# Attention in blocks of 16 queries and 8 heads, denominators by a TensorE product with ones, and one piece for the router's second choices

### Which function is being tuned?

```python
h = layernorm(x) * (1 + ca) + sa
q, k, v = heads(h @ Wq + bq), heads(h @ Wk + bk), heads(h @ Wv + bv)
scores = where(abs(i - j) <= half, q @ k.T / sqrt(8), -1e30)
attn = softmax(scores) @ v                 # per head
x = x + ga * ((attn @ W_o) @ Wfc + bfc)
h = layernorm(x) * (1 + cb) + sb
score = relu(h @ rw1 + rb1) @ rw2 + rb2    # router, top 2 of 8
out = sum over the two experts e of gate[e] * (relu(h @ W1[e] + b1[e]) @ W2[e] + b2[e])
x = x + gb * out
```

### What does the change do?

A block of scores is now 16 queries of 8 heads by 136 keys (SPAN = 16 + 120), so that a group holds two neighbouring blocks of 16 queries, for both halves of the heads. The row sums are no longer accumulated by ScalarE nor spread by products: TensorE multiplies the transposed exponentials by a block of ones (ones_h) as well as by the values, into the next 128 columns of pO, and VectorE takes the reciprocal of those and multiplies. Scores 1 stand behind the projection instead of ahead of it, the products of a tile begin before its last group is transposed, and normalise ends VectorE's step. In the step FIRST the order is a special one: there the second choices are made and placed in one piece, and two products without use (NFILL) stand behind it. The masks are kept for three kinds of tile instead of eight.

```diff
@@ -21,7 +21,10 @@
 HG = 4
+NH8 = H // 2
 QB = 32
+QT = 16
+QN = P // QT
 WIN = QB + 2 * HALO
...
@@ -31,7 +34,7 @@
 EDGE = HALO - MAX_W // 2
-SPAN = WIN - 2 * EDGE
+SPAN = QT + 2 * (HALO - EDGE)
 BANK = 512
...
@@ -199,10 +202,10 @@
         qT = sb("qT", [P, T], F32, attn)
-        masks = sb("masks", [P, TPB, 4 * SPAN], BF16, attn)
-        qbd = [sb(f"qbd{u}", [P, 2, 4, 4 * QB], F32, attn) for u in range(RING)]
+        masks = sb("masks", [P, 3, QN * SPAN], BF16, attn)
+        qbd = [sb(f"qbd{u}", [P, QN, NH8 * QT], F32, attn) for u in range(RING)]
         vrep = [sb(f"vrep{u}", [P, SB, D], F32, attn) for u in range(RING)]
-        pr = sb("pr", [P, HG, 4 * WIN], F32, attn)
+        pr = sb("pr", [P, 2, QN * WIN], F32, attn)
         hn = hn2[0:2]
...
@@ -332,9 +329,9 @@
                 for a in range(2):
-                    e.tensor_tensor(qbd[u][:, a, :, :].rearrange("p q (h t) -> p q h t", h=4),
-                                    qT[:, bass.ds(t * P, P)].rearrange("p (q a t) -> p q a t", q=4, a=1).broadcast_to([P, 4, 4, QB]),
-                                    strided(eqd[:, a, :], 0, [[0, 4], [1, 4], [0, QB]]), ALU.mult).then_inc(p_qb.sem, 1)
+                    e.tensor_tensor(qbd[u][:, 4 * a:4 * a + 4, :].rearrange("p q (h t) -> p q h t", h=NH8),
+                                    qT[:, bass.ds(t * P + 4 * a * QT, 4 * QT)].rearrange("p (q a t) -> p q a t", q=4, a=1).broadcast_to([P, 4, NH8, QT]),
+                                    strided(eqd[:, :], 0, [[0, 4], [1, NH8], [0, QT]]), ALU.mult).then_inc(p_qb.sem, 1)
 
...
@@ -579,23 +573,22 @@
+                e.tensor_scalar(eqh[:, :], cf[:, 0:4], pf[:, 0:1], None, ALU.is_equal).then_inc(p_con, 1)
+                e.tensor_scalar(ones_h[:, :].rearrange("p (h d) -> p h d", h=4), strided(cf[:, :], 0, [[1, 4], [0, HD]]),
+                                pf[:, 0:1], None, ALU.is_equal).then_inc(p_con, 1)
...
@@ -839,7 +830,7 @@
             FIRST = NT // 2 + 2
-            SECOND = FIRST + 4
+            NFILL = 2
             SENT = (2, 3, 3, 3, 3, 2, 3, 3, 3, 1, 1, 1, 2, 2)
...
@@ -848,13 +839,11 @@
 
-                a, x = gi // 2, gi % 2 * 2
-                return [(a + 2 * n, x + f, n * BANK + f * SPAN) for n in range(2) for f in range(2)]
+                return [(n, 2 * gi + f, n * BANK + f * SPAN) for n in range(2) for f in range(2)]
 
...
 
-                a, x = gi // 2, gi % 2 * 2
-                return t[:, :, :].rearrange("p (n a) w -> p n a w", a=2)[:, :, a, x * WIN:(x + 2) * WIN]
+                return t[:, :, 2 * gi * WIN:2 * (gi + 1) * WIN]
 
...
@@ -883,32 +872,32 @@
                 if 0 in blocks:
-                    v_tr.wait(e, i, u, back=1)
+                    v_tr.wait(e, i, u, 3, back=1)
                     p_vb.wait(e, i, u)
                     v_o.wait(e, i, u, back=1)
+                if 3 in blocks:
+                    v_tr.wait(e, i, u, back=1)
                 for n in blocks:
...
                     values = vbd[(j - 1 + n // SB) % RING]
+
+                    def part(hg):
+                        return strided(prT[w][:, hg // 2, 0:1], 2 * WIN * lo + (n - lo) * QB + hg % 2 * QT,
+                                       [[2 * WIN - QB, hi - lo + 1], [WIN, 2], [1, QT]])
+
                     for hg in range(HG):
-                        mm = e.matmul(pO[32 * hg:32 * hg + 32, lo * QB:(hi + 1) * QB], values[:, n % SB, 32 * hg:32 * hg + 32],
-                                      strided(prT[w][:, hg, 0:1], n * QB + lo * (WIN - QB), [[WIN - QB, hi - lo + 1], [1, QB]]),
-                                      start=n == 0, stop=n == KBLK - 1, skip_group_check=True)
+                        e.matmul(pO[32 * hg:32 * hg + 32, lo * QB:(hi + 1) * QB], values[:, n % SB, 32 * hg:32 * hg + 32],
+                                 part(hg), start=n == 0, stop=n == KBLK - 1, skip_group_check=True)
+                    for hg in range(HG):
+                        mm = e.matmul(pO[32 * hg:32 * hg + 32, P + lo * QB:P + (hi + 1) * QB], ones_h[:, :],
+                                      part(hg), start=False, stop=n == KBLK - 1, skip_group_check=True)
                 if KBLK - 1 in blocks:
...
 
-            def spread(e, i, u):
-                v_den.wait(e, i, u)
-                a_r.wait(e, i, u, back=1)
-                a_x.wait(e, i, u, back=1)
-                for q in range(4):
-                    mm = e.matmul(pR[:, q * QB:(q + 1) * QB], st_row[:, q, :], rsT[:, :], start=True, stop=True)
-                mm.then_inc(t_r.sem, 1)
-
             def project(e, i, u):
...
                 a_x.wait(e, i, u, back=2)
-                a_r.wait(e, i, u, back=1)
                 b = (i * 2 + u + (TPB - 2)) // TPB
...
@@ -917,30 +906,17 @@
 
-            def inverted(e, i, u):
-                w = 1 - u
-                a_e.wait(e, i, u, back=1)
-                v_den.wait(e, i, u, back=1)
-                e.reciprocal(rden[:, 0:4 * HG], rs[w][:, 0:4 * HG]).then_inc(v_den.sem, 1)
-
-            def denominators(e, i, u):
-                v_den.wait(e, i, u, 1)
-                t_r.wait(e, i, u, back=1)
-                e.transpose(rsT[:, :], rden[:, :]).then_inc(v_den.sem, 1)
-
             def normalise(e, i, u):
-                a_r.wait(e, i, u)
                 t_o.wait(e, i, u)
...
                 if is_first(i, u):
+                    e.sem_inc(v_den.sem, 1)
                     e.sem_inc(v_o.sem, 1)
                     return
+                v_o.wait(e, i, u, back=1)
+                e.reciprocal(rbc[:, :], pO[:, P:2 * P]).then_inc(v_den.sem, 1)
+                v_den.wait(e, i, u)
                 e.tensor_tensor(oT[:, :], pO[:, 0:P], rbc[:, :], ALU.mult).then_inc(v_o.sem, 1)
-
-            def to_rows(e, i, u):
-                t_r.wait(e, i, u)
-                v_o.wait(e, i, u, back=1)
-                e.activation(rbc[:, :], pR[:, 0:P], ACT.Copy).then_inc(a_r.sem, 1)
 
...
@@ -1057,25 +1034,21 @@
                 a_e.open(e)
-                a_r.open(e)
                 e.sem_inc(a_x.sem, 2 * a_x.n - 1)
...
                         v_tr.wait(e, i, u, gi + 1, back=1)
-                        if gi == 0:
-                            v_den.wait(e, i, u, back=1)
-                        for hg, q, lo in blocks_of(gi):
-                            k = 4 * hg + q
-                            e.activation(pr[:, hg, q * WIN + EDGE:q * WIN + EDGE + SPAN], scored(j, gi)[:, lo:lo + SPAN], ACT.Exp,
-                                         bias=nmax[:, k:k + 1], scale=-1.0, accum_out=rs[u][:, k:k + 1]).then_inc(a_e.sem, 1)
+                        for half_of_heads, q, lo in blocks_of(gi):
+                            k = QN * half_of_heads + q
+                            to = q * WIN + q % 2 * QT + EDGE
+                            e.activation(pr[:, half_of_heads, to:to + SPAN], scored(j, gi)[:, lo:lo + SPAN], ACT.Exp,
+                                         bias=nmax[:, k:k + 1], scale=-1.0).then_inc(a_e.sem, 1)
                         if gi == 0:
                             projected(e, i, u)
-                        if gi == 2:
-                            to_rows(e, i, u)
-                            if i * 2 + u == FIRST - 1:
-                                turned(e, 0)
+                        if gi == 2 and i * 2 + u == FIRST - 1:
+                            turned(e, 0)
 
...
@@ -1098,43 +1071,54 @@
                     tok, m = i * (2 * P) + u * P, (i * 2 + u) % TPB
-                    a, x = gi // 2, gi % 2 * 2
+                    edge = 0 if m == 0 else 2 if m == TPB - 1 else 1
                     for f in range(2):
...
                             of_head = slice(2 * QB * n, 2 * QB * (n + 1))
-                            e.matmul(scored(j, gi)[:, n * BANK + f * SPAN:n * BANK + (f + 1) * SPAN], qbd[j % RING][of_head, a, x + f, :],
-                                     kT[of_head, bass.ds(tok + ((x + f) * QB + EDGE), SPAN)], start=f == 0, stop=False, skip_group_check=True)
+                            first = tok + (2 * gi + f) * QT + EDGE
+                            e.matmul(scored(j, gi)[:, n * BANK + f * SPAN:n * BANK + (f + 1) * SPAN], qbd[j % RING][of_head, 2 * gi + f, :],
+                                     kT[of_head, first:first + SPAN], start=f == 0, stop=False, skip_group_check=True)
                     for n in range(2):
...
                         mm = e.matmul(scored(j, gi)[:, n * BANK:n * BANK + 2 * SPAN], rep[of_head, :],
-                                      masks[of_head, bass.ds(m, 1), x * SPAN:(x + 2) * SPAN].rearrange("p a w -> p (a w)"),
+                                      masks[of_head, edge, 2 * gi * SPAN:2 * (gi + 1) * SPAN],
                                       start=False, stop=True, skip_group_check=True)
                     mm.then_inc(t_s.sem, 1)
+
+                def first_step(i, u, j):
+
+                    scores(i, u, j, 2)
+                    e.wait_ge(v_sc, G1)
+                    project(e, i, u)
+                    e.wait_ge(a_sp, G1)
```

(101 more changed lines are left out.)

### What did one profiled run look like?

The page is one execution under the profiler, slowest core; times in us unless marked ns, Lnnn a source line. Parts: engine busy times, 40 slices in busy tenths (PEclk is TensorE's granted clock), DMA queues, the critical chain, the costliest instruction groups (busy, mean ns, idle before and its releaser), DMA issues.

```text
span 521.7 us, 17674 instructions
## 1 busy us (share of the span) xinstructions
PE 457.6 (88%) x5491; PEld 370.7 (71%) x5492; DVE 379.5 (73%) x990; ACT 373.1 (72%) x1549; POOL 344.1 (66%) x477
## 2 busy tenths in 40 slices
PE   7977889988888999869888889838999999999936
PEld 6545667766666546647666664428999999999936
DVE  7776999999999346998999973737655555678704
ACT  3663999999999865877999966506556666698730
POOL 6983265554588984687988885277777765554540
PEclk9997999999999998998999979959999999999988
DMA  9271211111111000121221077334343325422326
GB/s 225 68 216 42 63 43 41 42 33 36 43 43 42 21 1 23 33 73 43 63 73 46 26 224 189 87 104 98 83 115 103 90 76 171 133 67 86 98 66 213
DMA packets 67114, 43.59 MB, mean 84 GB/s; under 512 B 13422, under 2 KB 62326, under 8 KB 66906
## 3 DMA queue, kind: packets, MB, share of 16 engines
q1 hardware_dynamic: 61242, 33.02, 23.9%
q0 software_dynamic: 4544, 9.38, 4.9%
q10 hardware_dynamic: 1248, 0.20, 0.2%
HBM read 26.93 MB, written 15.64 MB: 82 GB/s over the span
## 4 chain that ended last, share of the span: by engine, by line
PE 65%; DVE 13%; issue 9%; POOL 6%; ACT 4%; SPq 2%; DVEq 0%; DMA 0%; POOLq 0%; ACTq 0%
PE pAm L1953 13%; PE pS L1105 10%; PE pO L893 8%; PE pSpm L1961 7%; PE pScm L1961 6%; PE pRF L904 5%; DVE prT L918 4%; PE pS L1515 3%; ACT pr L1071 3%; PE pS L1109 2%; POOL qbd L335 2%; PE pAm L1515 2%; POOL xs L1686 1%; DVE sc L389 1%; DVE nmax L1155 1%
## 5 line engine op out<-in xcount | busy, mean ns | idle before, releaser
L1071 ACT ACTIVATE pr<-pS,nmax 128x152 f32<-128x152 f32 x512 | 191.3, 388 | 12.4 <-DVE nmax L1155 12.4
L1776 ACT ACTIVATE act<-pAm,w1t 128x128 f32<-128x128 f32 x312 | 89.7, 376 | 56.6 <-PE pAm L1953 56.1
L1713 POOL DMA_INDIRECT y_scr<-ys,si x78 | 77.7, 997 | 47.6 <-PE pAm L1953 30.6
L1071 ACT ACTIVATION_READ_ACCUMULATOR pr<-pS,nmax 128x1 f32 x512 | 105.2, 206 | 0.0
L1155 DVE TENSOR_REDUCE nmax<-pS 128x4 f32<-128x608 f32 x128 | 96.8, 756 | 10.4 <-PE pS L1109 10.2
L1105 PE MATMUL pS<-kT,qbd 64*128 64x152 f32 x1024 | 98.1, 313 | 1.7 <-ACT pr L1071 1.2
L1953 PE MATMUL pAm<-hgT,w1t 128*128 128x128 f32 x624 | 83.8, 278 | 1.7 <-DVE w1t L1829 1.7
L1105 PEld LDWEIGHTS pS<-kT,qbd 64*128 64x128 f32 x1024 | 73.5, 189 | 15.1 <-issue 2.1
L1163 DVE STREAM_TRANSPOSE prT<-pr 128x640 f32<-128x640 f32 x96 | 79.8, 831 | 4.2
L1953 PEld LDWEIGHTS pAm<-hgT,w1t 128*128 128x128 f32 x624 | 77.2, 195 | 1.9 <-DVE w1t L1829 1.9
L1686 POOL DMA_INDIRECT xs<-h_all,pos_i x64 | 63.6, 993 | 20.2 <-issue 13.8
(11 more groups left out here) (306 smaller groups left out, 716.9 us busy)
## 6 DMA issues: line engine op xcount, KB each, us to landing
vrep<-v_scr SPq DMA_DIRECT2D x132, 64.0 KB
hg<-xs SPq DMA_DIRECT2D x78, 65.0 KB
h_all<-y_scr SPq DMA_DIRECT2D x16, 256.0 KB, 4.2
v_scr<-h_all SPq DMA_DIRECT2D x8, 256.0 KB, 3.0
w_all<-in_L_ffn_W SPq DMA_DIRECT2D x2, 1024.0 KB, 8.9
out<-h_all SPq DMA_DIRECT2D x16, 128.0 KB
x_all<-in_L_attn_x SPq DMA_DIRECT2D x3, 512.0 KB, 6.5
y_scr<-ys,si POOLq DMA_INDIRECT x78, 2.3
```

The costliest lines, as they stand in the source:

```text
L1071: e.activation(pr[:, hg, q * WIN + EDGE:q * WIN + EDGE + SPAN], scored(j, gi)[:, lo:lo + SPAN], ACT.Exp, bias=nmax[:, k:k + 1], scale=-1.0 ...
L1713: e.indirect_dma_start(out=y_scr, out_offset=bass.IndirectOffsetOnAxis(ap=si[:, j:j + 1].bitcast(U32), axis=0), in_=ys[j % R // 2][:, j % ...
L1776: e.activation(ac(u)[:, k, :], pU[u % W][:, k, :], ACT.Relu, bias=w1t[u // 2 % 4][:, u % 2, FF + D + k:FF + D + k + 1]).then_inc(a_up.sem, 1)
```

### How long did it take before?

| | |
|---|---|
| median of 3 runs | 532.34 us (523.68 to 556.94) |
| profiled execution: time, span | 523.4 us, 521.7 us |
| PE busy | 457.6 us, 88% |
| PEld busy | 370.7 us, 71% |
| DVE busy | 379.5 us, 73% |
| ACT busy | 373.1 us, 72% |
| POOL busy | 344.1 us, 66% |
| mean granted TensorE clock | 0.961 of full |

### Faster or slower?

The kernel now needs 4.7% more time.

The changed kernel takes 548.69 us (median of 10 runs, 543.82 to 558.79), the kernel before, timed beside it, 525.0 us (517.07 to 556.94): ratio 1.0471, 95% interval 1.0405 to 1.0537, so 4.7% slower. The forecast was 527 us, 513 to 541. The profiled execution took 543.67 us, span 541.9 us.

What follows compares the result with a forecast made beforehand. A TensorE-VectorE loop, no engine alone, was taken to bound the kernel: the profiled 523.4 us, plus 5 to 6 for the longer loop, minus 2 at most for the choices, so plus 3 to 4: 527 us, range 513 to 541.

Steps and rivals of the forecast that it cites:

- no engine alone was the limit: In the 32-tile attention loop of the kernel before, TensorE and VectorE in a loop set the 6.98 us a tile.
- the reads taken from ScalarE: ScalarE loses 512 accumulator reads, 105.2 us busy; it waits for maxima and reads partly overlap exponentials, so nothing counted.
- the loop named: Kernel before, 6.98 us a tile: scores 3, maximum, turn, scaling of pO, projection, products of prT, scores 2, scores 3.
- one term of the sum: the reciprocal: VectorE's new 128-column reciprocal in each attention tile, put at some 0.3 us.
- The other links: New loop besides reciprocal and scaling: maximum 0.65, turn 0.77, projection 0.5, products 0.93 and 1.45, three scores 0.76 each.
- the forecast of 7.2 us for the loop: Changed attention tile, scores 3 round to scores 3: 7.2 us, 0.2 more on some 30 tiles, plus 5 to 6 us.
- VectorE's work: VectorE in each changed attention tile: cheaper maxima, two small operations fewer, a reciprocal more; near 6.5 us.
- the way to a gain that the prediction kept open: Attention loop shorter than added up, VectorE's 6.5 us sets the pace: 0.45 us on each of 30 tiles, 510 us.
- TensorE's work: TensorE in each changed attention tile: loses row spreading and some columns, gains second pO products; 6.6 to 6.7 us.
- The choices: Second part: four pieces and a placement leave running tiles, minus 4 to 5 us, return as one block; net minus 2.

### Why was the prediction wrong?

The cause of the slowdown is the loop between TensorE and VectorE, which grew from 6.98 to 7.72 us a tile: about 0.74 us on some 29 tiles, 21 us. In the changed kernel each engine waits for the other once a tile, TensorE 1.47 us for the scaled pO and VectorE 0.65 us for scores 3. Two parts of the change do it. Scores 1 were put behind the projection, between two links of the loop; with that order alone put back, the changed kernel took 518.58 us and 6.95 us a tile, beside 520.54 us for the kernel before. The same order put into the kernel before, with nothing else, lengthened its tile from 6.98 to 7.49 us. And the denominators are inverted in pO's layout, 128 columns at a time, which takes 0.92 us in the middle of the loop; with a plain copy in its place the kernel took 517.97 us and 7.06 us a tile. Either edit alone takes back nearly all of the loss. With the order put back VectorE's own work, 19.90 of 20 us, sets the 6.95 us; with the copy the loop still sets the 7.06 us. The second cause is the clock of TensorE, some 7 us.

**The mechanism of the changed kernel was right.** The prediction said that no engine alone was the limit, that the reads taken from ScalarE would count nothing, and that the loop runs from scores 3 over VectorE and the projection through scores 1 and back. Link by link this is the loop of the trace. ScalarE's idle time ahead of its exponentials grew from 12.4 to 100.3 us. TensorE's added products alone did no harm: with the order put back and the copy together, the kernel ran 6.27 us a tile with all of them. For the kernel before the loop named was not the one of the trace: there VectorE waited 0.20 us for scores 0, and the critical chain (119 to 127 us) went on over the scaling and the last turn straight to the products, past the projection. The change moved the loop to scores 3 and through the projection.

**The step that failed is one term of the sum: the reciprocal.** The loop was added up link by link to 7.2 us, in which the reciprocal was put at some 0.3 us, like the multiplication of the same 128 columns, and reciprocal and scaling together at 0.6. The reciprocal took 0.92 us, and from its start to the projection's were 1.30 us (124.84 to 126.14). The other links, put at 6.58 us, took 6.42. The trace of before had a reciprocal of 16 columns and one of 32 (busy us in all, mean ns of one):

```profile
L924 DVE RECIPROCAL rden<-rs 128x16 f32<-128x16 f32 x33 | 7.0, 211 | 0.0
...
L1851 DVE RECIPROCAL gates<-m 128x32 f32<-128x32 f32 x1 | 0.4, 353 | 0.0
```

That is 8.9 ns for each added column. By these two, 128 columns come to an estimate of 1.2 us, more than the 0.92 measured but far from 0.3; a copy of the same 128 columns took 0.25 us. The price was to be read from two rows of the same operation, and was taken from another operation. With 0.92 for 0.3, the forecast of 7.2 us for the loop becomes 7.8, against 7.72 measured, and the time 527 + 0.6 x 29 = 544 us. That this meets the profiled 543.67 us is partly luck: two parts that the sum leaves out, the clock (+7.5) and the earlier start (-7.1), cancel. The same term is in VectorE's work, put at 6.5 us a tile; 18.04 busy us of 20 make 6.96. So the way to a gain that the prediction kept open, a loop short enough for VectorE to set the pace, would have given 6.95 us a tile, and no gain in the tiles.

The Trainium skill, in VectorE: DVE Perf Modes, section First, the fixed hardware budget, says that the reciprocal is an iterative divide with a repeat count of 8. The trace agrees only in that a column is dear: (920 - 211) / 112 = 6.3 ns, against some 2 ns in the copy (0.251 / 128). No run shows the repeats themselves.

**Left out: the clock.** The prediction priced TensorE's work and not what its longer wait would do. TensorE's wait in each tile went from 0.44 to 1.47 us, and among the running tiles the granted clock fell to 1.2 GHz seven times instead of twice, 1.49 us each: 7.5 us more. The two falls of before came shortly behind a wait of 3.33 us and behind the router's work. With 1.16 us of useless products in that wait the falls went away, and the kernel took 532.57 us (532.1 to 534.12) at the same 7.72 us a tile. The length of the wait does not tell it alone: up to the router the changed kernel had two falls with 1.47 us of waiting in each 7.72 us, the kernel before with the new order five with 1.08 us in each 7.49, the changed kernel with the order put back none with 0.89 us in each 6.95, and the kernel before none with 0.44 us. The Trainium skill, in TensorE: Matmul & The Clock Gate, section What's actually happening, says that the default is the lower clock and activity releases it; the filled wait agrees with that.

**Left out: the start.** Attention began 7.1 us earlier in the changed kernel. In the kernel before, a comparison of a single element on VectorE took 6.95 us; in the changed kernel it took 0.36 us, three more operations of that kind took 0.80 to 0.98 us instead of 0.15, and the window half was ready 5.8 us earlier (37.75 for 43.52). The other 1.3 us come behind it, where the masks are made, and were not looked into. Attention began at 51.0 to 51.4 us in both traces with the preparation of the kernel before, and at 44.3 to 45.5 us in all five with that of the changed kernel, so this isn't chance of one execution; which line of the change does it was not tried. This part of the difference made the changed kernel look better than its loop.

**The choices**, made in one piece instead of four and a placement, were forecast at minus 2 us net and come near it: over the five intervals of the second choices the kernel lost 1.9 us, of which 5 x 0.74 = 3.7 are the loop. The clock fell twice there in either kernel, so about -1.8 us remains. It is a remainder; that part was not tried alone.

The whole, from the traces: 21.0 (loop) + 7.5 (clock) - 7.1 (start) - 1.8 (choices) + 0.4 (the router's interval) + 0.4 (behind the loop) = 20.4 us, against 20.2 between the spans.

### What carries over to other kernels?

Where two engines hand work to each other once a tile, add up the loop of hand-overs link by link, and put what doesn't belong to it (here scores 1) into the wait that it leaves, not between its links. Price an operation by rows of the same operation at other widths, above all a reciprocal: 16 columns took 0.21 us and 128 took 0.92, so it is cheaper on the few values that there are before they are spread (inverting first was not tried in the changed kernel). Work saved on an engine that waits (here 105.2 us of accumulator reads) bought nothing, and a longer wait of TensorE can cost a second time through its clock.

### What did the runs show of the hardware?

A comparison of single elements on VectorE took 6.95 us in the kernel before, while GpSimd ran operations one behind the other; in the changed kernel the same operation took 0.36 us. Timeline of VectorE and of GpSimd in the kernel before:

```profile
32.63 6.95 DVE L389 TENSOR_TENSOR sc<-sc 1x1 f32<-1x1 f32 x1
```

```profile
37.90 1.26 POOL L638 TENSOR_TENSOR wcg<-modbc,wc 128x512 f32<-128x512 f32 x1
39.12 0.45 POOL L639 TENSOR_TENSOR wcg<-modbc,wc 128x128 f32<-128x128 f32 x1
```

It ended at 39.58, when GpSimd's row of operations ended (39.57). In the second trace with the same instructions ahead of attention it took 6.96 us again. The changed kernel has such a row of GpSimd too, and there VectorE's operations came in between, each ending within 0.1 us of the end of a GpSimd operation:

```profile
32.66 0.36 DVE L386 TENSOR_TENSOR sc<-sc 1x1 f32<-1x1 f32 x1
...
33.05 0.98 DVE L388 TENSOR_TENSOR sc<-sc 1x1 f32<-1x1 f32 x1
```

The Trainium skill, in SBUF — State Buffer, section SBUF: two separate sides, says of a port pair shared by the two engines that it is an exclusive lock for a whole instruction, which a VectorE operation with two SBUF inputs needs too while GpSimd reads SBUF. The changed kernel agrees with that; in the kernel before the wait lasted over seven instructions that GpSimd began meanwhile, and not one, and why is open. Whether each execution of the kernel before has this stall stays open too: only two were traced.

With the clock at 1.2 GHz eight score products took 1.28 to 1.39 us instead of 0.73 to 0.79, and each of the seven falls among the running tiles of the changed kernel lasted 3.4 us.
